# Token rows transposed and written in the first steps of the shared expert; last down product behind the placing products

### What is the reference?

```python
def _expert(x, wg, wu, wd):
    return jax.nn.silu(x @ wg) * (x @ wu) @ wd
shared_out = _expert(x, shared_gate, shared_up, shared_down)      # (4, 513, 256), hidden 704
probs = jax.nn.sigmoid(x @ Wr * routing_bias)                     # 7 experts
scores, idx = jax.lax.top_k(probs, 2)
scores = scores / scores.sum(-1, keepdims=True)
...
for e in range(7):
    combined = combined + _expert(xf, routed_gate[e], routed_up[e], routed_down[e]) * weights[:, e:e + 1]
return shared_out + combined.reshape(b, s, d)
```

### What was edited?

The ten transposes, their three copies on ScalarE and with them the write of the rows move from steps 5 to 7 (copies 6 to 8) to steps 0 to 2 (copies too). `count` now waits for the last copy, since it writes the same PSUM tile; the wait for `counts_read` goes from the first transpose to the placing products. `place` comes ahead of the last down product.

```diff
@@ -886,9 +886,7 @@
 
                 def turn_tokens(i):
 
-                    if i == 0:
-                        pe.wait_ge(routing.counts_read, 1)
-                    else:
+                    if i:
                         pe.wait_ge(tok_moved, i)
                     for b, n in enumerate(range(2 * i, min(2 * i + 2, NT))):
                         a = routing.tiles[n]
@@ -962,15 +960,16 @@
                     shared_first(s)
                     if s >= LAG:
                         shared_down(s - LAG)
+                    if s < 3:
+                        turn_tokens(s)
                     if s == 3:
+                        pe.wait_ge(tok_moved, 3)
                         routing.count(pe, y_ps)
-                    if 5 <= s < 8:
-                        turn_tokens(s - 5)
                 shared_down(NS - 3)
                 shared_down(NS - 2)
+                pe.wait_ge(routing.counts_read, 1)
+                routing.place(pe, y_ps, spot)
                 shared_down(NS - 1)
-                pe.wait_ge(tok_moved, 3)
-                routing.place(pe, y_ps, spot)
                 turn_picked(1)
                 for u in range(1, MOE_TILES + 1):
                     pair(u, 0)
@@ -1043,8 +1042,8 @@
                             act.activation(up_half[:, :], ps[64:P, 0:N], ACT.Copy).then_inc(up_done, 1)
                     if s >= 1:
                         high(s - 1)
-                    if 6 <= s < 9:
-                        move_tokens(s - 6)
+                    if s < 3:
+                        move_tokens(s)
                 move_picked(1)
                 for u in range(1, MOE_TILES + 1):
                     gate(u, 0)
```

### Where does the old version spend its time?

The page is one execution under the profiler, slowest core; times in us unless marked ns, Lnnn a source line. Parts: engine busy times, 40 slices in busy tenths (PEclk is TensorE's granted clock), DMA queues, the critical chain, the costliest instruction groups (busy, mean ns, idle before and its releaser), DMA issues. The chain is left out here.

```text
span 459.7 us, 8155 instructions; the slowest of 8 cores (447.9 to 459.7 us)
## 1 busy us (share of the span) xinstructions
PE 401.1 (87%) x3147; PEld 350.8 (76%) x3147; DVE 211.5 (46%) x685; ACT 185.7 (40%) x420; POOL 88.8 (19%) x93
## 2 busy tenths in 40 slices
PE   1989989999869899629999999999977879999886
PEld 1979768666659898529899899988877857766786
DVE  2466558999417465501222222222235332775354
ACT  3444446778323523201222222222135352887251
POOL 3010025000000005030343477230000125600000
PEclk9999969999988799958999999999978996999889
DMA  7989050000030004953699987997050000000001
GB/s 212 190 163 201 16 173 0 4 0 1 1 124 0 2 1 139 316 220 109 220 275 331 237 301 192 261 260 278 1 172 14 0 1 0 2 1 1 3 1 36
DMA packets 16455, 51.26 MB, mean 112 GB/s; under 512 B 3209, under 2 KB 7184, under 8 KB 14624
## 3 DMA queue, kind: packets, MB, share of 16 engines
q0 software_dynamic: 4704, 33.03, 22.9%
q1 hardware_dynamic: 11712, 17.70, 15.2%
HBM read 48.61 MB, written 2.12 MB: 110 GB/s over the span
## 5 line engine op out<-in xcount | busy, mean ns | idle before, releaser
L927 PEld LDWEIGHTS Ef_ring<-all_oall,Ef_raw 128*128 128x128 f32 x440 | 55.5, 200 | 2.4 <-issue 1.2
L927 PE MATMUL Ef_ring<-all_oall,Ef_raw 128*128 128x128 f32 x440 | 56.8, 284 | 0.5 <-issue 0.5
L1020 ACT ACTIVATE Ef_gate<-Ef_ring 128x256 f32<-128x256 f32 x42 | 16.1, 385 | 86.6 <-PE Ef_ring L927 86.6
L1075 DVE TENSOR_TENSOR all_oall<-Ef_ring,Ef_gate 128x256 f32<-128x256 f32 x28 | 11.9, 425 | 77.8 <-ACT Ef_gate L1020 77.8
L1344 ACT ACTIVATE L0t_prob<-L0t_s,L0t_least 128x130 f32<-128x130 f32 (+1 forms) x64 | 29.0, 529 | 15.2 <-DVE L0t_least L1395 14.3
L1395 DVE CUSTOM_DVE_ANT_0 L0t_s<-L0t_s,L_biastile 128x130 f32<-128x130 f32 (+1 forms) x64 | 29.6, 522 | 6.6 <-PE L0t_s L1251 5.9
L945 PE MATMUL Ef_y<-Ef_raw,all_oall 128*128 128x256 f32 (+1 forms) x120 | 32.5, 388 | 0.0
L945 PEld LDWEIGHTS Ef_y<-Ef_raw,all_oall 128*128 128x128 f32 (+1 forms) x120 | 19.8, 190 | 4.5 <-issue 3.3
L1266 PE MATMUL L0t_t<-all_identf,L0t_prob 128*128 128x128 f32 x160 | 21.6, 284 | 1.4 <-ACT L0a_probt L1356 1.0
L1395 DVE CUSTOM_DVE_ANT_0 L1t_s<-L1t_s,later_mask 128x258 f32<-128x258 f32 (+1 forms) x32 | 17.4, 585 | 10.9 <-PE L1t_s L1251 10.7
L927 PE MATMUL Ef_ring<-all_oall,W_raw 128*128 128x128 f32 x176 | 21.6, 275 | 0.0
(11 more groups left out here) (428 smaller groups left out, 989.5 us busy)
## 6 DMA issues: line engine op xcount, KB each, us to landing
L_biastile<-fwd_scr SPq DMA_DIRECT2D x4, 1032.0 KB, 14.8
W_raw<-in_gu SPq DMA_DIRECT2D x1, 1408.0 KB, 6.1
fwd_scr<-tok_fwd SPq DMA_DIRECT2D x1, 1296.0 KB, 17.0
tok_raw<-in_w SPq DMA_DIRECT2D x2, 512.0 KB, 6.0
W_raw<-in_ff SPq DMA_DIRECT2D x1, 1024.0 KB, 5.4
F_raw<-in_ff SPq DMA_DIRECT2D x1, 1024.0 KB, 7.5
all_landing<-in_wqkv SPq DMA_DIRECT2D x1, 768.0 KB, 10.3
W_raw<-in_down SPq DMA_DIRECT2D x1, 768.0 KB, 5.2
```

Source lines behind the costliest of these rows:

```text
L927: mm = pe.matmul(to[:, i * P:(i + 1) * P], w[:, k, m * P:(m + 1) * P], picked[u % 2][:, k, :], start=(k == 0), stop=(k == KT - 1), skip_gr ...
L1020: ins = act.activation(gate_sb[t % 2][:, 0:2 * P], ps[:, 0:2 * P], ACT.Silu)
L1075: dve.tensor_tensor(to[:, :, :].rearrange("p b n -> p (b n)"), ps[:, 2 * P:4 * P], g[:, 0:2 * P], ALU.mult).then_inc(pair_hid, 1)
```

### How long did it take before?

| | before |
|---|---|
| time, median of 3 | 460.85 us |
| time of the profiled execution | 461.47 us |
| its span, slowest core (1) | 459.7 us |
| spans of the 8 cores | 447.9 to 459.7 us |
| PE (TensorE matmul) busy | 401.1 us, 87% |
| DVE (VectorE) busy | 211.5 us, 46% |
| ACT (ScalarE) busy | 185.7 us, 40% |
| POOL (GpSimd) busy | 88.8 us, 19% |
| DMA | 51.26 MB, mean 112 GB/s |

### Did it help?

The kernel now needs 0.67% less time.

The changed kernel takes 458.86 us (median of 19 runs, 454.21 to 491.3); the kernel before takes 460.85 us in the 19 runs beside them. The ratio of the two, over runs that no disturbance hit, is 0.9933 with a 95% interval of 0.9907 to 0.9959: 3.1 us less (1.9 to 4.3). The profiled execution took 455.73 us, its slowest core is core 3.

What follows compares the result with a forecast made beforehand. The prediction took a transfer, not an engine, to bound this stretch. TensorE going on at 200.3 instead of 203.66 us saves 3.4 us, smoother late steps perhaps 0.5 us more: 457.0 us, range 452.0 to 460.3.

Steps and rivals of the forecast that it cites:

- The kernel waits for a transfer there, and GpSimd can't ask for the tokens until the rows have landed: Before the gathered tokens: TensorE stands still 11.53 us; GpSimd has the token numbers at 192.3 us, issues the gather at 200.74.
- The tokens, asked for early, are served only behind the weights that are queued ahead of them: GpSimd's software queue: token gather issued at about 192 us instead of 200.7, its rows landing only after the weight gathers.
- tokens that overtake the weights: Token gather not held back by weights: 2.92 us from issue to use, TensorE resumes at 195.2, 452.5 us; one chance in four.
- Without the write the weights end 1.5 us earlier and the tokens land 0.8 us behind them: Weight stream without the write's 0.5 of 7.2 MB: ends near 198.5 us, some 1.5 us earlier; tokens about 0.8 us behind.
- The transposes ahead of the routing delay the index by 1 us: Ten transposes ahead of the routing, where VectorE had 0.28 us of slack: index and gathers about 1 us later.
- strongest case for slower: Early transposes and copies delay the index over 3 us, weights end after 202, later tiles short: 462.5 us; slower: 0.04.
- Perhaps 0.5 us more from smoother late steps: Late steps, rid of the moved work, run smoother: perhaps 0.5 us less on top of TensorE's earlier restart.

### Why was the prediction right, and which of its terms were off?

The main cause of the gain is that the token rows are written to DRAM before the weight gathers start, instead of among them. With the write alone held back to its old place, and all else changed, the kernel took 464.85 us beside 465.09 us of the kernel before (ratio 0.9992, 0.9943 to 1.0041), and TensorE went on 44.8 us after the stage's start, as against 43.9 us before and 41.0 us changed. With the write early and the placing products left where they were, the ratio was 0.9883 (0.9801 to 0.9966).

The prediction was 457.0 us, 3.85 us less; measured are 458.86 us, and 3.1 us less by the ratio of 0.9933. The mechanism was right, one small term failed and one was too large. The terms, one by one, with means over the eight cores where nothing else is said:

- *The kernel waits for a transfer there, and GpSimd can't ask for the tokens until the rows have landed.* Right. The first token gather went from 40.9 to 31.5 us after the stage's start. The time from issue to use, 2.98 us in the mean of the cores before, no longer follows a landing.
- *The tokens, asked for early, are served only behind the weights that are queued ahead of them.* Right: they took 9.47 us from issue to use. With the weights of only two tiles ahead of them, those of the third asked for behind them, they took 4.31 us, and the kernel 453.3 us beside 465.09 us of the kernel before (ratio 0.9813). The other case that was allowed for, tokens that overtake the weights (452.5 us, one chance in four), did not occur. In the Trainium skill, "DMA: Bandwidth & Descriptors", section "Two DMAs through the same engine are not ordered", it is said that within one queue of one DMA engine the descriptors start in order. By this the tokens start behind the weights, and this case's traces agree (9.47 us against 4.31 us). The same page, section "Queues, rings and completion order", has the engine take turns, packet by packet, between the queues that have work. The trace of the kernel before agrees: from 186 to 200 us on core 1 the write's queue moved 522 packets and the weights' queue 559, with 0.52 MB and 4.36 MB in them, and the write took 19.9 us and landed with the end of the weights.
- *Without the write the weights end 1.5 us earlier and the tokens land 0.8 us behind them.* The write landed 24.85 us after the issue of the first weight gather (40.90 - 16.05); the tokens are used 23.98 us after it in the changed kernel (40.98 - 17.00). The prediction's terms (a landing at 200.74 us of the trace against a stream that ends at 198.5, and 0.8 us back) make 1.4 us; measured are 0.9 us. So this term was 0.5 us too large; which half of it was is not separated.
- *The transposes ahead of the routing delay the index by 1 us.* Right: measured 0.95 us (16.05 to 17.00). The row of step 1 in the timeline of core 3 after shows where:

```profile
161.86 0.43 DVE L1104 TENSOR_TENSOR Ef_shared<-Ef_ring,Ef_gate 128x258 f32<-128x258 f32 x1 [0.96 <-PE Ef_ring L47]
```

  VectorE now waits 0.96 us for TensorE's product of step 1, where it was 0.28 us on core 1 before; in the mean over the cores it went from 0.27 to 1.09 us, and the wait in step 4 from 1.71 to 1.96 us. The strongest case for slower had the index more than 3 us late, over three times what was measured.
- *Perhaps 0.5 us more from smoother late steps.* This term failed. The token numbers do come 0.75 us earlier (31.32 to 30.57 us), but they are not on the path: before the change TensorE stood still for 10.5 to 14.8 us ahead of the gathered tokens, after it for 7.9 to 12.2 us. The kernel with smooth late steps and a late write gained nothing (ratio 0.9992).

The sum, in the means over the cores: 2.98 us for the gather that no longer follows a landing, plus 0.87 us from the stream, less 0.95 us for the index, makes 2.9 us, which is the measured shift of the restart, split up, and not a second measurement of it; the prediction had 3.4 us there. It is near the 3.1 us of the whole kernel. The 14 tiles behind it took no longer (131.8 us before, 131.0 us after). Against the forecast of 3.85 us, 0.5 us are missing for the late steps and 0.5 us for the stream; the whole kernel won 0.2 us more than its restart, which one trace of each kernel does not explain.

So the change made the issue of the token gather 9.4 us earlier and won 2.9 us. The other 6.5 us were given back as waiting in the queue. With the weights of the third tile asked for behind the tokens, the restart came 5.6 us earlier still; 1.7 us of this were lost again in the later tiles, 0.9 us of them in waits for late weights and tokens.

### What carries over to other kernels?

When an engine waits for a gather, look at two things apart: what lets the gather be issued, and what lies ahead of it in its queue. Taking the first away only moves the wait to the second, if the queue is full; the gain is then bounded by the end of the stream that is queued ahead. In this kernel a small write that a later gather must read was cheap before the large stream of loads and dear within it, and small loads that were needed first gained by standing ahead of large ones that were needed later. Both are worth a look wherever a gather and a stream share a queue.

### What did the runs show of the hardware?

- A write of 0.5 MB took about 3 us by itself (issued at 164.3 us on core 3 after, its traffic in two slices of 1.5 us) and 19.9 us when it was issued at 180.8 us among the weight gathers: it landed only when these 6.7 MB were through, although it is on another queue and is a thirteenth of their size. Nearly 5 of the 19.9 us passed before its first packet moved, for a reason that stays open.
- The two queues took turns by packets, not by bytes: from 186 to 200 us of core 1 before, 522 packets of the write (0.52 MB) went beside 559 of the weights (4.36 MB); from 186 to 194 us it was 319 beside 319 on core 2 and 296 beside 296 on core 0. A stream with rows of 1 KB thus had about a tenth of the bytes beside one with packets of about 8 KB.
- What lay ahead in the queue set the time of a small gather: the same 128 token rows, 0.13 MB, took 2.98 us from issue to use once the weights were through, 4.31 us behind the end of two tiles' weights, 9.47 us behind three tiles'.
- An earlier result off the path gained nothing: within the kernel before, the token numbers came between 30.2 and 33.0 us after the stage's start, and the two cores that had them first (30.2 and 30.3 us) were the last and the last but one to restart (45.0 and 44.6 us), as GpSimd still waited for the rows to land.
